# Moving four small element-wise jobs to GpSimd in a fused attention and graph-network kernel, with new step orders on every engine

**Trace summary.** The page is one execution under the profiler, slowest core; times in us unless marked ns, Lnnn a source line. Parts: engine busy times, 40 slices in busy tenths (PEclk is TensorE's granted clock), DMA queues, the critical chain, the costliest instruction groups (busy, mean ns, idle before and its releaser), DMA issues.

```text
span 2175.9 us, 50271 instructions
## 1 busy us (share of the span) xinstructions
PE 2043.6 (94%) x14454; PEld 1977.4 (91%) x14454; DVE 1605.5 (74%) x4748; ACT 1578.1 (73%) x4959; POOL 457.0 (21%) x715
## 2 busy tenths in 40 slices
PE   6799999999999999999999999999999999999985
PEld 5699999999999999999999999999999999999974
DVE  4677777777787777787777787777777777777763
ACT  4677777777777777777777777777777777777752
POOL 0012222212222212222211222221122221122221
PEclk8899999999999999999999999999999999999996
DMA  5422222222222222222222222222222222222200
GB/s 143 105 61 64 61 63 60 60 70 60 61 66 56 68 68 55 65 65 56 72 60 59 65 66 55 68 60 63 65 62 59 64 60 67 63 60 56 54 20 8
DMA packets 141391, 136.90 MB, mean 63 GB/s; under 512 B 22564, under 2 KB 141352, under 8 KB 141352
## 3 DMA queue, kind: packets, MB, share of 16 engines
q1 hardware_dynamic: 139912, 135.24, 24.7%
q10 hardware_dynamic: 1440, 1.18, 0.2%
HBM read 48.24 MB, written 12.58 MB: 28 GB/s over the span
## 4 chain that ended last, share of the span: by engine, by line
PE 42%; issue 38%; POOL 11%; DVE 5%; ACT 2%; ACTq 1%; POOLq 0%; DMA 0%; DVEq 0%; SPq 0%
PE bank L531 6%; PE bank L532 6%; PE bank L536 6%; PE bank L521 4%; PE bank L522 4%; PE bank L523 4%; POOL cz L1215 3%; PE bank L633 2%; PE bank L617 2%; POOL um L1209 2%; POOL std_b L1199 2%; PE bank L630 2%; POOL cz L1217 2%; DVE stat_b L1123 1%; PE bank L607 1%
## 5 line engine op out<-in xcount | busy, mean ns | idle before, releaser
L813 ACT ACTIVATE prob<-prob,nmax 128x256 f32<-128x256 f32 x768 | 381.2, 501 | 0.0
L1011 DVE CUSTOM_DVE_ANT_0 prob<-bank,adj_in 128x256 f32<-128x256 f32 x768 | 291.4, 420 | 54.6 <-PE bank L607 39.4
L808 ACT ACTIVATE junk<-prob 128x256 bf16<-128x256 f32 x768 | 311.6, 412 | 12.0 <-DVE nmax L1011 12.0
L1209 POOL TENSOR_TENSOR um<-um,adjT 128x256 f32<-128x256 f32 x128 | 91.5, 737 | 1031.1 <-ACT um L905 1031.1
L825 ACT ACTIVATE pt_hi<-bank 128x512 fp32r<-128x512 f32 x384 | 229.4, 598 | 104.4 <-PE bank L633 93.2
L531 PE MATMUL bank<-h_hi,w_hi 128*128 128x256 f32 x1152 | 297.0, 286 | 2.9 <-ACT h_hi L877 2.8
L532 PE MATMUL bank<-h_hi,w_lo 128*128 128x256 f32 x1152 | 293.7, 283 | 0.0
L1037 DVE TENSOR_TENSOR pt_lo<-bank,pt_hi 128x512 fp32r<-128x512 f32 x384 | 259.9, 683 | 28.4 <-ACT pt_hi L825 25.3
L617 PE MATMUL bank<-ident,prob 128*128 128x128 f32 x1536 | 230.2, 276 | 41.3 <-DVE pt_lo L1037 20.7
L1085 DVE TENSOR_TENSOR m_lo<-bank,m_hi 128x512 fp32r<-128x512 f32 x192 | 132.5, 690 | 153.7 <-ACT m_hi L892 153.7
L617 PEld LDWEIGHTS bank<-ident,prob 128*128 128x128 f32 x1536 | 180.2, 141 | 59.1 <-DVE pt_lo L1037 24.3
(11 more groups left out here) (152 smaller groups left out, 5664.5 us busy)
## 6 DMA issues: line engine op xcount, KB each, us to landing
stack<-qk_part SPq DMA_DIRECT2D x1122, 64.0 KB, 2.0
xin<-in_x_dram SPq DMA_DIRECT2D x32, 384.0 KB, 3.1
x<-in_x_dram SPq DMA_DIRECT2D x32, 384.0 KB, 3.1
out_dram<-cz SPq DMA_DIRECT2D x32, 384.0 KB, 2.5
adj_in<-in_adj_dram SPq DMA_DIRECT2D x32, 256.0 KB, 2.7
um<-in_adj_dram SPq DMA_DIRECT2D x32, 256.0 KB, 2.7
prob<-in_L_gnn_Wq_dram SPq DMA_DIRECT2D x3, 192.0 KB, 2.5
prob<-in_L_gnn_Wk_dram SPq DMA_DIRECT2D x2, 192.0 KB, 4.6
```

The lines of the kernel that those rows point to most:

```text
L808: act.activation(junk[:, n, :], prob[:, h // 2 % 2, h % 2, n, :], ACT.Abs, accum_out=asum[:, h, n:n + 1]).then_inc(s_abs, 1)
L813: act.activation(p, p, ACT.Exp, bias=nmax[:, h, n:n + 1], scale=-1.0, accum_out=esum[:, h, n:n + 1]).then_inc(s_exp, 1)
L1011: dve.tensor_tensor_reduce(prob[:, h // 2 % 2, h % 2, n, :], bank[bank_of(f"S{h}")][:, n * N:(n + 1) * N], adj_in[:, n, :], -2.0, 3.0e38, ...
```

**Timings so far.**

- time, median of 3: 2176.73 us
- profiled execution, its own time: 2177.7 us
- its span: 2175.9 us
- TensorE matmul, share of the span: 94%
- TensorE weight load: 91%
- VectorE: 74%
- ScalarE: 73%
- GpSimd: 21%
- granted TensorE clock over the span, in full speeds: 0.984

**Task.**

```python
# x: 32 x 256 x 384, adj: 32 x 256 x 256, all float32; one graph at a time is independent
x = layernorm(x + attention(x, adj))     # 12 heads of 32, scores = q k^T / sqrt(384) + 2 adj
x = layernorm(x + gnn(x, adj))           # 2 layers

# attention: softmax over keys, rows whose scores are all 0 give 0, then p v, then Wo
# one gnn layer:
m_left, m_right = h @ W_left.T, h @ W_right.T
u_left, u_right = h @ m_left.T / sqrt(384), h @ m_right.T / sqrt(384)
u = u_left * triu(adj, 0) + u_right * triu(adj, 1).T      # pair scores, two triangles
e = exp(u) * adj
ctx = (e / (sum(e) + 1e-10)) @ (h @ W_lin.T + b_lin)
h = relu(layer_norm(ctx))
```

**Patch.** Four jobs go to GpSimd: the adds of the two triangles of the pair scores (from VectorE, step `u`), the rounding of the exponentials (from ScalarE, step `e`), their remainders (from VectorE, step `e`; the two are the new GpSimd step `low`), and the repeating of the row factors (from VectorE, the end of step `N`; the new step `spread`). The orders of all engines are written anew, and the PSUM banks of `XT`, `QK`, `V`, `O` and `R` are dealt out anew.

```diff
             "pe": [
-                ("V",), ("T", 0), ("S", 2), ("T", 1), ("S", 3), ("PV", 0), ("ht", 0), ("AT",), ("S", 4), ("PV", 1),
-                ("m", 0, 0), ("m", 0, 1), ("XT",), ("T", 2), ("lin", 0), ("S", 5), ("T", 3), ("S", 6), ("m", 0, 2),
-                ("PV", 2), ("S", 7), ("u", 0, 0), ("R", 0), ("PV", 3), ("QK", 0), ("u", 0, 1), ("u", 0, 2),
-                ("T", 4), ("T", 5), ("S", 8), ("PV", 4), ("T", 6), ("ctx", 0), ("T", 7), ("PV", 5), ("S", 9),
...
+                ("V",), ("T", 0), ("S", 2), ("S", 3), ("T", 1), ("PV", 0), ("ht", 0), ("AT",), ("S", 4), ("PV", 1),
+                ("m", 0, 0), ("m", 0, 1), ("XT",), ("T", 2), ("S", 5), ("m", 0, 2), ("T", 3), ("S", 6), ("QK", 0),
+                ("u", 0, 0), ("T", 4), ("PV", 2), ("u", 0, 1), ("R", 0), ("u", 0, 2), ("PV", 3), ("S", 7),
+                ("lin", 0), ("S", 8), ("PV", 4), ("T", 5), ("ctx", 0), ("T", 6), ("S", 9), ("PV", 5), ("T", 7),
...
             "pool": [
-                ("affine",), ("residual",), ("AT",), ("e", 0), ("ctx", 0), ("keep",), ("H", 0), ("e", 1), ("H", 1),
+                ("affine",), ("spread", 0), ("residual",), ("AT",), ("keep",), ("u", 0), ("e", 0), ("low", 0),
+                ("ctx", 0), ("spread", 1), ("H", 0), ("H", 1), ("spread", 2), ("u", 1), ("e", 1), ("low", 1),
                 ("H", 2), ("ctx", 1), ("O",),
             ],
...
-        A_BANK = {"XT0": 1, "XT1": 3, "QK0": 2, "QK1": 3, "QK2": 1, "V0": 3, "V1": 1, "O0": 3, "O1": 0, "AT": 2, "R0": 0, "R1": 1, "R2": 2,
+        A_BANK = {"XT0": 3, "XT1": 0, "QK0": 1, "QK1": 3, "QK2": 0, "V0": 1, "V1": 3, "O0": 2, "O1": 3, "AT": 2, "R0": 3, "R1": 0, "R2": 1,
...
+                    if name == "u":
+                        l, = arg
+                        for J in range(NT):
+                            pool.wait_ge(u_mask, at(t, 4, 2 * l + J + 1))
+                            o, other = 2 * J * P, 2 * (1 - J) * P
+                            pool.tensor_tensor(um[:, J, o:o + P], um[:, J, o:o + P], um[:, J, other:other + P],
+                                               ALU.add).then_inc(u_add, 1)
+                    if name == "low":
+                        l, = arg
+                        pool.wait_ge(u_full, at(t, 4, 2 * l + 2))
+                        for J in range(NT):
+                            wait_apart(pool, u_adj, at(t, 4, 2 * l + J + 1))
+                            pool.tensor_copy(e_part(m_hi, l, J), ex(J)).then_inc(e_hi_s, 1)
+                            pool.wait_ge(e_hi_s, at(t, 4, 2 * l + J + 1))
+                            pool.tensor_tensor(e_part(m_lo, l, J), ex(J), r32(e_part(m_hi, l, J)),
+                                               ALU.subtract).then_inc(e_lo_s, 1)
+                    if name == "spread":
+                        c, = arg
+                        hs = slice(PER * c, PER * (c + 1))
...
+                        wait_apart(pool, s_rn, at(t, HC, c + 1))
+                        pool.tensor_copy(factors_out[:, :].rearrange("p (n j w) -> p n j w", n=NT, w=HD),
+                                         rsum[:, hs, :].rearrange("p j n -> p n j").unsqueeze(3).to_broadcast(
+                                             [P, NT, PER, HD])).then_inc(s_rx, 1)
```

More of the change, by code:

```diff
@@ L272, in adj_resnorm_kernel @@
         STAGE_OF = {"XT": "N", "QK": "N", "V": "A", "S": "A", "N": "A", "R": "A", "T": "A", "PV": "A", "OV": "A", "H": "A", "O": "A",
-                    "LN": "A", "adj": "A", "keep": "B", "AT": "B", "ht": "B", "m": "B", "lin": "B", "u": "B", "e": "B",
+                    "LN": "A", "adj": "A", "keep": "B", "AT": "B", "ht": "B", "m": "B", "lin": "B", "u": "B", "e": "B", "low": "B", "spread": "A",
                     "ctx": "B", "z": "B", "zc": "C", "affine": "C", "residual": "C", "store": "C"}
@@ L277, in adj_resnorm_kernel @@
             "sp": [
-                ("AT",), ("XT",), ("store",), ("QK", 0), ("V",), ("adj",), ("QK", 1), ("QK", 2),
+                ("AT",), ("QK", 0), ("XT",), ("V",), ("store",), ("adj",), ("QK", 1), ("QK", 2),
             ],
             "pe": [
[8 rows of a table removed]
[8 rows of a table added]
             ],
             "act": [
[6 rows of a table removed]
[6 rows of a table added]
             ],
             "dve": [
[7 rows of a table removed]
[7 rows of a table added]
             ],
             "pool": [
-                ("affine",), ("residual",), ("AT",), ("e", 0), ("ctx", 0), ("keep",), ("H", 0), ("e", 1), ("H", 1),
+                ("affine",), ("spread", 0), ("residual",), ("AT",), ("keep",), ("u", 0), ("e", 0), ("low", 0),
+                ("ctx", 0), ("spread", 1), ("H", 0), ("H", 1), ("spread", 2), ("u", 1), ("e", 1), ("low", 1),
                 ("H", 2), ("ctx", 1), ("O",),
@@ L905, in body @@
                             act.activation(ex(J), ex(J), ACT.Exp, scale=SCALE).then_inc(u_exp, 1)
[L906 to L911, removed]
                     if name in ("z", "zc"):
@@ L1024, in body @@
                                                  op1=ALU.mult).then_inc(s_rn, 1)
[L1025 to L1032, removed]
                     if name == "T":
@@ L1102, in body @@
                                               ALU.mult).then_inc(u_mask, 1)
[L1103 to L1113, removed]
                     if name == "ctx":
@@ L1209, in body @@
                             pool.tensor_tensor(ex(J), ex(J), adjT[:, J, :], ALU.mult).then_inc(u_adj, 1)
+                    if name == "u":
[17 more added lines that the diff above has]
+                        hs = slice(PER * c, PER * (c + 1))
+                        if c > 0:
+                            pool.wait_ge(ot_add, at(t, HC, c))
+                        elif not first:
+                            pool.wait_ge(ot_add, at(t - 1, HC, HC))
+                        wait_apart(pool, s_rn, at(t, HC, c + 1))
+                        pool.tensor_copy(factors_out[:, :].rearrange("p (n j w) -> p n j w", n=NT, w=HD),
+                                         rsum[:, hs, :].rearrange("p j n -> p n j").unsqueeze(3).to_broadcast(
+                                             [P, NT, PER, HD])).then_inc(s_rx, 1)
                     if name == "affine":
```

**Outcome.** Run time went down by 1.3%.

The changed kernel takes 2148.95 us (2145.89 to 2151.16, four runs) against 2177.03 us before (2175.99 to 2177.95, four runs): a ratio of 0.987, 95% interval 0.9853 to 0.9887, 28.1 us faster.

The account below looks back on a forecast made before the run. The prediction took TensorE to bound the steady turns, with 62 us of waits as the ceiling. A third of it won, 20 us, less 3 us for the drain, gave about 2159 us, range 2128 to 2200.

Parts of the forecast that it names:

- Faster: Whole kernel: the changed kernel takes less time than before, chance 0.60; within 0.2% had 0.12, slower 0.28.
- TensorE bounds the turns: Steady turns: TensorE is busy 580.6 of 600 us, so about 3.2% is left to win.
- The ceiling of 62 us: Steady turns, some 1950 us: named TensorE waits of 32 us per 1000 us give about 62 us at most.
- VectorE's and ScalarE's load: Steady turns: queues there make `pt_lo` late; the change takes about 4 us a turn off VectorE, 1.7 us off ScalarE.
- The chain to `ctx`: Masked scores to `ctx`: about 1.2 us more a layer on GpSimd, hidden in steady turns by layer 0's `lin`.
- The filler's size: `lin` of layer 0, between the last pair-score matmul and `ctx`: twenty matmuls of 0.34 us, 6.8 us.
- A third of the ceiling: Steady turns: a third of the 62 us of TensorE waits is won, 20 us.
- The drain gets 3 us longer: End of the run: the longer chain on GpSimd shows only there, costing some 3 us.
- GpSimd's work may slow VectorE beside it: Rival: VectorE slowed, or `ctx`, `R` and exponentials wait for GpSimd, 1 us a turn; 2210 us with drain; slower 0.28.

**Why the prediction was right, and where its steps were not.**

Faster was right, and 2148.95 us lies within the forecast 2128 to 2200; the likeliest time, 2159 us, was 10 us too high. The main cause is one wait of TensorE that the new step orders removed: ahead of the products of attention head 4 it lost 0.77 us in each turn of the loop (a turn is one pass of the pipeline, 30 of them equal), some 22 us over 28 turns. The new orders with no job moved took 2163.6 us against 2178.3, so 14.7 us are the orders' (the PSUM banks dealt out with them included): that wait is gone there, but another of 0.36 us a turn stands ahead of the last projection. The jobs moved on top of the orders give the other 14.6 us, for the most part by taking that new wait away (0.34 of the 0.47 us by which a turn gets shorter). The same jobs moved in the old orders cost 57 us (2235.6 us).

- *TensorE bounds the turns, and its idle time, 3.2%, is what can be won.* Right in kind: the turn went from 64.87 to 64.00 us, and 22.7 of 28.3 us came from 28 equal turns. The ceiling of 62 us was too low, since waiting also stands in the busy time: the same 14454 matmuls took 9.4 us less of it.
- *VectorE's and ScalarE's load is what makes the remainder of the transposed probabilities (`pt_lo`) late.* This step failed. With the jobs on GpSimd and the old orders VectorE had 108 us less work, and the products still waited 28.1 us for it, 62 times, as against 27.4 before. What made it late was distance: the transposes of head 4 were issued 2 us ahead of the products that need their remainder. They ended at about 1031.87 us of that trace, the rounding on ScalarE followed at 1031.96 for products due at 1032.6, and rounding and remainder take 0.60 and 0.69 us. The new order issues the transposes 8 us ahead. That wait is the largest that went, and it went with the orders alone, all jobs back on VectorE and ScalarE. No run moved these transposes alone.
- *The chain to `ctx`, the matmuls with the exponentials, gets longer on GpSimd, and `lin`, the layer's linear step, as a filler hides it.* Right in kind, and stronger than the sum had it. Without the new order `ctx` lost 1.86 us a turn instead of 0.44. With `lin` put back early in the changed kernel the run took 2277.3 us, 128 us more than the changed kernel. The filler's size was wrong: it was put at 6.8 us, twenty matmuls of 0.34 us, but such matmuls start every 0.176 us, so that it is 3.5 us. `lin` also covers the eviction of heads 0 to 3, whose bank head 4 takes (2.22 us of wait without it).
- *A third of the ceiling, 20 us, as the jobs' relief.* The size was near by luck: the 20 us were to come from an earlier `pt_lo`, and came from another place. The relief has worth only under the new orders and banks, and there because they set the last projection, `QK` 2, close behind the scores whose bank it takes. With all jobs back VectorE, busy without a break, reads those scores so late that `QK` 2 waits 0.36 us a turn; in the changed kernel 0.02. None of the three pieces alone brings the time back up: adds back 2147.3, parts of the exponentials (rounding and remainder) back 2147.2, row factors' copy back 2142.6 us, all three 2163.6. At `QK` 2 the copy alone and the parts alone cost nothing (0.01 us), the adds 0.11 us, all three 0.36 us: alone they fit into slack, or nearly, and together they exceed it.
- *The drain gets 3 us longer.* It got 3.7 us shorter, 129.8 against 133.5 us from the first matmul of the first turn that is no longer full to the end. With the orders alone it was 129.1, so the shortening came with the orders, and the jobs on top of them cost 0.7 us, not 3. The mean granted clock of these stretches is 0.87 and 0.86, and 0.88 with the orders alone; how much of the 3.7 us that makes is open.
- *GpSimd's work may slow VectorE beside it, or be waited for, 2210 us.* The second half is what the jobs alone did in the old orders, 2235.6 us. The first did not show in the changed kernel: all VectorE instructions that both kernels have took 9 us less in sum, and the remainder of the probabilities 683 ns in the median before and 685 after. The one that had suffered was itself moved: the exponentials' remainder on VectorE took 412 to 426 ns beside no GpSimd instruction (60 of 128), but 731 to 1020 in 31 of the 35 cases that ran beside GpSimd's own remainder `ho_lo`. With the new orders alone none of the 128 ran beside it, and none took over 425 ns: there the order, and not the move, ended the slowing. On GpSimd it takes 725 to 747. The Trainium skill, SBUF — State Buffer, section "Who interferes with whom", says that a VectorE instruction with both inputs in SBUF contends with a GpSimd instruction that reads SBUF. The exponentials' remainder has both inputs in SBUF, and its 1020 ns beside `ho_lo`, which reads SBUF, agree.

So the direction rested on one right step, the filler. That the time came out inside the range is in part luck: the gain that was put down to lighter engines at `pt_lo` belongs there to the order of the steps, and the lighter engines won their half at a place that the prediction does not name.

**What to carry to other kernels.**

When an engine at 75% holds up one at 97%, look first at how far ahead the producer was issued, by the trace's start times: a wait from too little distance does not move when the engines between get lighter, as 108 us less work on VectorE showed. Moving work to a slower idle engine lengthens a chain, so it needs a filler on the bounding engine in the same change: the jobs without the new orders lost 57 us here, and the changed kernel without its filler 128 us. A filler can also leave a hole where it stood: moved alone in the old orders it lost 29 us, 1.46 us a turn of it at the step behind its old place. Put moved jobs back one by one and also all together: slack hides each of them.

**What was not expected.**

- A job less for VectorE may have made the kernel slower: the changed kernel with the copy of the row factors left on VectorE took 2142.6 us (2141.9 to 2145.3) against 2149.0 (2145.9 to 2151.2). The intervals of the ratios only touch, and why is open. In the two traces, 7.0 us apart, 4.5 us lie in the 28 equal turns (1789.3 against 1793.8) and 2.6 us ahead of them, where the granted clock of the first 150 us was 0.90 against 0.87.
- Against 2149.0 us the three pieces are worth -1.7, -1.7 and -6.3 us put back one at a time (the first two within the runs' spread) and +14.6 us put back together: no sum of single steps gives the whole.
- Reordering alone made some VectorE instructions faster: the exponentials' remainder, up to 1020 ns before, took at most 425 ns with the new orders and no job moved, since it no longer ran beside GpSimd's subtraction `ho_lo`.
- In the kernel with `lin` of layer 0 put back early, TensorE waited 2.2 us ahead of head 4 in each turn, and its granted clock fell from 2.4 to 1.2 GHz within 2 us of the end of that wait in 24 of 30 turns; over 1000 to 2000 us the mean was 0.98. The changed kernel, where that wait is not there, had 1.00 in the same stretch. The 24 turns were 0.24 us longer on average than the six without the fall, and those six were 3.8 us longer than turns of the changed kernel, so waiting and not the clock makes most of the 128 us.
